# The low halves of the feed-forward weights made in 32 pieces, in the order of use, from other staging buffers

**Profiler page.** One profiled execution on the slowest core, in us unless ns is written; L12 is line 12 of the kernel. 1 busy time (PEld: TensorE's weight loads), 2 busy tenths in 40 slices (PEclk: granted clock), 3 DMA queues, 4 the chain that ended last, 5 costly groups with the idle time before them and its releaser, 6 DMA issues.

```text
span 718.2 us, 11921 instructions
## 1 busy us (share of the span) xinstructions
PE 640.4 (89%) x3756; PEld 531.3 (74%) x3756; DVE 542.0 (75%) x1430; ACT 317.9 (44%) x577; POOL 297.4 (41%) x213
## 2 busy tenths in 40 slices
PE   0578999999998989889898998979798999999998
PEld 0566888988887866666575766656687889889887
DVE  3999869779887358687877969786789767596662
ACT  3453533524433534655555565553452524435222
POOL 4255472555623532323423332332035644643542
PEclk9999999999998998999999999998999999999999
DMA  9102000000000000000000000000000000000000
GB/s 341 68 1 68 0 1 1 0 0 0 2 1 1 1 0 1 1 1 2 0 0 0 0 0 0 0 0 1 1 0 1 2 30 0 0 29 0 29 0 30
DMA packets 6964, 11.06 MB, mean 15 GB/s; under 512 B 1041, under 2 KB 5905, under 8 KB 6545
## 3 DMA queue, kind: packets, MB, share of 16 engines
q1 hardware_dynamic: 6928, 10.63, 4.1%
HBM read 8.53 MB, written 2.10 MB: 15 GB/s over the span
## 4 chain that ended last, share of the span: by engine, by line
PE 54%; DVE 24%; issue 13%; ACT 5%; POOL 2%; SPq 1%; DVEq 1%; ACTq 0%; POOLq 0%
PE bank L1418 35%; PE bank L1564 16%; PE bank L1424 4%; DVE work L802 3%; DVE work L844 1%; DVE x L874 1%; DVE work L597 1%; DVE equal L573 1%; DVE rs L431 1%; DVE equal L581 1%; DVE work L479 1%; DVE work L585 1%; DVE rs L427 1%; DVE equal L570 1%; ACT work L1174 1%
## 5 line engine op out<-in xcount | busy, mean ns | idle before, releaser
L1290 POOL TENSOR_TENSOR workr<-work,workr 128x512 fp32r<-128x512 f32 x64 | 100.4, 1569 | 173.0 <-ACT workr L990 173.0
L1418 PE MATMUL bank<-workr,wg 128*128 (+1 forms) x384 | 101.6, 400 | 3.2 <-DVE work L597 3.2
L1564 PEld LDWEIGHTS bank<-wd,workr 128*128 128x128 f32 x768 | 99.9, 191 | 5.4 <-POOL workr L1290 0.8
L1564 PE MATMUL bank<-wd,workr 128*128 128x256 f32 x768 | 102.8, 283 | 0.0
L1418 PE MATMUL bank<-workr,wu 128*128 (+1 forms) x384 | 98.9, 393 | 0.0
L1424 PE MATMUL bank<-cst,work 128*128 128x128 f32 (+1 forms) x368 | 58.6, 284 | 43.5 <-DVE work L479 25.2
L990 ACT ACTIVATE workr<-work 128x512 fp32r<-128x512 f32 x64 | 40.4, 631 | 110.0 <-DVE work L597 56.5
L1424 PEld LDWEIGHTS bank<-cst,work 128*128 128x128 f32 (+1 forms) x368 | 43.4, 146 | 61.7 <-issue 40.3
L1418 PEld LDWEIGHTS bank<-workr,wu 128*128 128x128 f32 x384 | 73.4, 191 | 15.9
L1418 PEld LDWEIGHTS bank<-workr,wg 128*128 128x128 f32 x384 | 69.8, 193 | 15.7 <-DVE work L597 3.7
L597 DVE SCALAR_TENSOR_TENSOR work<-work,bank 128x512 f32<-128x512 f32 x64 | 43.7, 683 | 49.6 <-PE bank L1418 23.6
(11 more groups left out here) (151 smaller groups left out, 1172.9 us busy)
## 6 DMA issues: line engine op xcount, KB each, us to landing
x<-in_u SPq DMA_DIRECT2D x4, 512.0 KB, 6.8
out<-x SPq DMA_DIRECT2D x3, 512.0 KB, 3.0
work<-in_wu SPq DMA_DIRECT2D x1, 1024.0 KB, 5.9
work<-in_wg SPq DMA_DIRECT2D x1, 1024.0 KB, 8.0
work<-in_wd SPq DMA_DIRECT2D x1, 1024.0 KB, 11.8
work<-in_win SPq DMA_DIRECT2D x1, 640.0 KB, 3.6
work<-in_de SPq DMA_DIRECT2D x1, 512.0 KB, 10.6
work<-in_ue SPq DMA_DIRECT2D x1, 512.0 KB, 11.4
```

What stands on the lines that cost most here:

```text
L1290: gp.tensor_tensor(gus[:, LO, n % 2, :], gu[:, n % 2, :], gus[:, HI, n % 2, :].bitcast(fp32), ALU.subtract)\
L1418: last = nc.tensor.matmul(out, lhsT, rhs, start=n == 0, stop=n == len(pairs) - 1)
L1564: last = nc.tensor.matmul(o, lhsT, rhs, start=u % NU == 0 and m == 0 and g % 2 == 0, stop=u == NU - 1 and m == 2, skip_group_check=True)
```

**Timings so far.**

| what | value |
|---|---|
| time, median of 3 runs | 715.59 us (712.74 to 715.64) |
| the profiled execution: its own time, and its span | 720.03 us, 718.2 us |
| busy, share of the span | PE 89%, VectorE 75%, ScalarE 44%, GpSimd 41% |
| chain that ended last | PE 54%, VectorE 24%, issue 13%, ScalarE 5%, GpSimd 2% |
| VectorE busy, 40 to 60 us / 60 to 80 us | 18.81 us / 19.17 us of 20 |
| PE busy, 0 to 20 / 20 to 40 / 40 to 60 / 60 to 80 us | 0.00 / 12.77 / 17.02 / 15.82 us of 20 |
| PE busy, 100 to 120 us and each 20 us to 220 us | 20.00 us of 20 |
| VectorE work before the first normalization ends | 25.05 us |
| first gated product on VectorE (L597) starts | 40.52 us |
| low half of de on GpSimd | 2.39 us from 47.34 us |
| low half of ue on GpSimd | 2.40 us from 53.91 us |

**Computes.**

```python
x = x + 0.5 * ffn(layernorm(x)); x = x + attn(layernorm(x)); x = x + 0.5 * ffn(layernorm(x))   # x: 2048 x 256

def ffn(hidden_states, W_q, keys, down_embed, up_embed, gate_w, up_w, down_w):
    queries = (hidden_states @ W_q).reshape(2, n, 64)
    routing = jnp.einsum('tnd,tdk->tnk', queries, keys)
    scores2, idx2 = jax.lax.top_k(routing, 8)
    ...                                       # the 8 best of the 8 x 8 sums: scores, indices
    de, ue = down_embed[indices], up_embed[indices]
    ew = jnp.einsum('nh,nkh->nk', x, de)
    ew = jax.nn.silu(ew) * jax.nn.softmax(scores, axis=-1)
    experts_states = jnp.einsum('nk,nkh->nh', ew, ue)
    mlp = jax.nn.silu(x @ gate_w) * (x @ up_w) @ down_w
    return mlp + experts_states
```

**Modification.**

- The whole weights are staged elsewhere: wq in a buffer of the routing, wg in the expert units' buffers, wu in the place of their coefficients, wd in that of the last block's transposed tokens, de and ue at the end of the work buffer.
- The low halves of wg, wu, wd, de and ue are made by GpSimd in 32 instructions of 128x256 (8, 8, 8, 4 and 4), in the order in which the units use them; the first seven start after the first two blocks are normalized, the others come between the low halves of the units' own results.
- TensorE waits, before each product and accumulation of the first block, for the piece that it uses. ScalarE makes the high halves of de and ue later, and waits for the last piece of wd before it writes the last block's transposed tokens.
- VectorE no longer waits for weights, and normalizes the fourth block after the second unit's step instead of before it.
- In the first layer the two blocks of the hardware loop are written out.

```diff
-        stage, at = {}, after_norm
-        for name, t in (("wq", wq), ("wu", wu), ("wg", wg), ("wd", wd), ("de", de), ("ue", ue)):
-            n = t.shape[2] * t.shape[3]
-            if name == "wd":
-                assert at <= after_routing
-                at = after_routing
-            stage[name] = work[0:t.shape[0], at:at + n]
-            at += n
-        assert at <= WORK["work"]
+        hT_words = 2 * KD * BT
+        staged = nc.alloc_sbuf_tensor_at("staged", [P, WORK["workr"]], fp32, offset=base)
+        coefs_at = BLOCKS * hT_words + 2 * NEXP
+        end = WORK["work"] - KD * NEXP - EC * DM
+        assert end >= used["ffn", "work"] and KD * INTER <= 4 * BT
+        stage = {"wq": work[:, after_routing - GT * NEXP:after_routing - GT * NEXP + KD * P],
+                 "wg": work[:, after_routing:after_routing + KD * INTER],
+                 "wu": staged[:, coefs_at:coefs_at + KD * INTER],
+                 "wd": staged[:, (BLOCKS - 1) * hT_words:(BLOCKS - 1) * hT_words + FC * DM],
+                 "de": work[:, end:end + KD * NEXP],
+                 "ue": work[:, end + KD * NEXP:end + KD * NEXP + EC * DM]}
...
-        SPLITS = [("wq", wq, "v"), ("wu", wu, "p"), ("wg", wg, "p"), ("wd", wd, "p"), ("de", de, "p"), ("ue", ue, "p")]
+        SPLITS = [("wq", wq, "v"), ("wg", wg, "p"), ("wu", wu, "p"), ("wd", wd, "p"), ("de", de, "p"), ("ue", ue, "p")]
+        LO_AT = {0: (("wg", 0), ("wu", 0), ("wg", 1), ("wu", 1), ("wg", 2), ("wu", 2), ("wd", 0)),
+                 1: (("wg", 3), ("wu", 3), ("wd", 1), ("wd", 2)), 2: (("wg", 4), ("wu", 4), ("wd", 3), ("wd", 4)),
+                 3: (("wg", 5), ("wu", 5), ("wd", 5), ("wd", 6)), 4: (("wg", 6), ("wu", 6), ("wd", 7)),
+                 5: (("wg", 7), ("wu", 7)), 6: (("de", 0), ("de", 1), ("ue", 0)),
+                 7: (("de", 2), ("ue", 1)), 8: (("de", 3), ("ue", 2)), 9: (("ue", 3),)}
+        LO_DONE = {piece: n + 1 for n, piece in enumerate(itertools.chain(*LO_AT.values()))}
...
-            for name in ("wq", "wu", "wg"):
+            for name in ("wq", "wg", "wu"):
...
                 factors("odd")
-                if L == 0:
-                    wait_split(dve, SPLITS[:3])
 
                 step(0, 0, S)
-                for n in (2, 3):
-                    dve.wait_ge(S["hps"], nth((n - 1) * KD))
-                    normalized(NORDER[n] * GT, xn[:, n % 2, :, :], GT, S["xn"])
+                dve.wait_ge(S["hps"], nth(KD))
+                normalized(NORDER[2] * GT, xn[:, 0, :, :], GT, S["xn"])
                 step(1, 0, S)
+                dve.wait_ge(S["hps"], nth(2 * KD))
+                normalized(NORDER[3] * GT, xn[:, 1, :, :], GT, S["xn"])
                 routing(0, S, 0)
                 routing(0, S, 1)
                 step(2, 0, S)
@@ -751,16 +763,15 @@
...
                 if L == 0:
-                    wait_split(dve, SPLITS)
-                trips = BLOCKS - 2 if L == 0 else BLOCKS - 1
-                with dve.Fori(0, trips) as i:
-                    ch.enter(i, ROUTE + (GT if L == 0 else 0))
-                    ffn_block(i, S, True, L)
-                    ch.leave(trips)
-                if L == 0:
+                    for i in range(BLOCKS - 2):
+                        ffn_block(i, S, True, L)
                     ffn_block(BLOCKS - 2, S, True, L, front_early)
                     ffn_block(BLOCKS - 1, S, False, L, front_late)
                 else:
+                    with dve.Fori(0, BLOCKS - 1) as i:
+                        ch.enter(i, ROUTE)
+                        ffn_block(i, S, True, L)
+                        ch.leave(BLOCKS - 1)
                     ffn_block(BLOCKS - 1, S, False, L)
...
                 if L == 0:
-                    split_hi(SPLITS[3:])
-                    wait_split(act, SPLITS[:3])
+                    split_hi(SPLITS[3:4])
                 step(0, 0, S)
                 scores(0, S, 1)
                 step(1, 0, S)
@@ -1070,18 +1080,24 @@
                 transposed_hi(2)
                 step(3, 0, S)
                 query(2)
+                if L == 0:
+                    split_hi(SPLITS[4:5])
                 step(4, 0, S)
+                if L == 0:
+                    wait_lo(act, ("wd", FC - 1))
                 transposed_hi(3)
                 query(3)
+                if L == 0:
+                    split_hi(SPLITS[5:6])
                 step(5, 0, S)
                 if L == 0:
-                    wait_split(act, SPLITS)
-                with act.Fori(0, BLOCKS - 2 if L == 0 else BLOCKS - 1) as i:
-                    ffn_block(i, S, True)
-                if L == 0:
+                    for i in range(BLOCKS - 2):
+                        ffn_block(i, S, True)
                     ffn_block(BLOCKS - 2, S, True, front_early)
                     ffn_block(BLOCKS - 1, S, False, front_late)
                 else:
+                    with act.Fori(0, BLOCKS - 1) as i:
+                        ffn_block(i, S, True)
                     ffn_block(BLOCKS - 1, S, False)
...
-            def ffn_block(i, S, more, first=False, late=(), front=None, last=False):
+            def weights_lo(pieces):
+
+                where = {name: (n + 1, t) for n, (name, t, _) in enumerate(SPLITS)}
+                for name, n in pieces:
+                    number, t = where[name]
+                    pool.wait_ge(w_hi, number)
+                    lo_half, hi_half = t[:, LO], t[:, HI].bitcast(fp32)
+                    whole = stage[name].rearrange("p (a b) -> p a b", b=t.shape[3])
+                    at = (slice(None), slice(None), slice(P * n, P * (n + 1))) if name in ("wg", "wu", "de") else (slice(None), n)
+                    gp.tensor_tensor(lo_half[at], whole[at], hi_half[at], ALU.subtract).then_inc(w_lo["p"], 1)
+
...
-                    if u in late:
-                        split_lo(pool, gp, "p", SPLITS[u + 2:u + 3], u + 2)
+                    if fresh:
+                        weights_lo(LO_AT.get(u, ()))
...
                 if L == 0:
                     constants()
-                    split_lo(pool, gp, "p", SPLITS[:3], 0)
-                    split_lo(pool, gp, "p", SPLITS[3:4], 3)
-                ffn_block(0, ffn_s[L], True, True, (2, 3) if L == 0 else ())
+                    pool.wait_ge(ffn_s[0]["xn"], nth(2 * GT))
+                ffn_block(0, ffn_s[L], True, True, L == 0)
...
-                if L == 0:
-                    wait_split(pe, SPLITS[:3])
                 products(0, 0, S, True)
...
                 if L == 0:
-                    wait_split(pe, SPLITS[:4])
                     pe.wait_ge(prep, PREPARED)
                 accumulate(0, 0, S)
...
                 if L == 0:
-                    wait_split(pe, SPLITS)
-                with pe.Fori(0, BLOCKS - 2 if L == 0 else BLOCKS - 1) as i:
-                    ffn_block(i, S, True)
-                if L == 0:
+                    for i in range(BLOCKS - 2):
+                        ffn_block(i, S, True)
                     ffn_block(BLOCKS - 2, S, True, front_early)
                     ffn_block(BLOCKS - 1, S, False, front_late)
...
+                if S is ffn_s[0] and isinstance(i, int) and u + i * NU < NU:
+                    wait_lo(pe, ("wd" if kind == "F" else "ue", n))
...
+                if S is ffn_s[0] and isinstance(i, int) and u + i * NU < NU:
+                    wait_lo(pe, *((("wg", n), ("wu", n)) if kind == "F" else (("de", n),)))
...
```

More of the change, by code:

```diff
@@ L15 @@
 from contextlib import ExitStack
+import itertools
 SEQ, DM, P = 2048, 256, 128
@@ L343, in split_lo_halves, with wait_lo, wait_lo_attention @@
                 last.then_inc(w_lo[by], 1)
-        def wait_split(eng, weights):
-            for by, s in w_lo.items():
-                eng.wait_ge(s, len([w for w in weights if w[2] == by]))
+        def wait_lo(eng, *pieces):
+            eng.wait_ge(w_lo["p"], max(LO_DONE[piece] for piece in pieces))
+        def wait_lo_attention(eng, n):
+            eng.wait_ge(w_lo["p"], len(LO_DONE) + n)
         @block.sync
@@ L381, in _ @@
             sync.wait_ge(w_hi, len(SPLITS))
-            wait_split(sync, SPLITS)
+            sync.wait_ge(w_lo["v"], 1)
+            sync.wait_ge(w_lo["p"], len(LO_DONE))
             sync.wait_ge(ffn_s[0]["hps"], nth(BLOCKS * KD))
@@ L656, in front_early @@
                 elif u == NU:
-                    wait_split(dve, SPLITS + SPLITS_A[:2])
+                    wait_lo_attention(dve, 2)
                     while most.n < most.count:
@@ L1312, in constants, with ffn_block @@
                 gp.memset(state[:, :], 0.0).then_inc(prep, 1)
-            def ffn_block(i, S, more, first=False, late=(), front=None, last=False):
+            def weights_lo(pieces):
[7 more added lines that the diff above has]
+                    gp.tensor_tensor(lo_half[at], whole[at], hi_half[at], ALU.subtract).then_inc(w_lo["p"], 1)
+            def ffn_block(i, S, more, first=False, fresh=False, front=None, last=False):
                 for u in range(NU):
@@ L1489, in ffn @@
```

(6 more changed lines are left out.)

**After the run.** The kernel now needs 0.76% more time.

| what | before | after |
|---|---|---|
| time, median (5 runs each) | 715.46 us (712.74 to 715.64) | 721.77 us (719.32 to 722.58) |
| ratio to before | | 1.0076, 95% interval 1.0049 to 1.0104 |
| profiled execution, span | 718.2 us | 720.7 us |
| first normalization ends on VectorE | 25.05 us | 18.56 us |
| gated product of the second unit starts on VectorE | 44.68 us | 33.73 us |

The kernel is slower by 0.8%, and yet its early part is faster. The chain of waits of the changed kernel, 0 to 130 us (start us, duration us, engine, tile, line), has lost its three long operations: the first two, of the layernorm's factors (varc, rs), take 0.18 and 0.17 us where the earlier trace rows has 2.50 and 4.42 us, and the third isn't on the chain any more. From 43.86 to 70.78 us the chain now lies on GpSimd and on waits there (L1306 makes low halves of a unit's own results, L1339 is a piece).

A forecast was written before the change was run, and what follows sets the result against it. VectorE was taken to set the pace until about 80 us, and TensorE to be full afterwards. A saving of 13.2 us less about 5 given back left 8 us, near 707 us, range 701 to 713.

The forecast's parts named there:

- three long operations: Eight-column operations on VectorE's early chain, 2.50, 4.42 and 4.45 us, read as held by GpSimd's wu, wg and wd low halves.
- VectorE sets the pace until 80 us: Early part: VectorE bounds until about 80 us, then TensorE is full, so time saved on VectorE's early chain shortens the end.
- Some 2.4 us more are saved in the routing: VectorE operations inside GpSimd's low halves of de and ue: held the same way, some 2.4 us more to save.
- The two operations: VectorE's 1.83 us L511 inside de's low half and a like one inside ue's, said to hold some 2.4 us.
- The pieces between the units give back 4.5 to 6.5 us: Seventeen GpSimd pieces beside VectorE's routing, 13.6 us of GpSimd time: a third to a half charged as loss.
- The charge: Loss expected from seventeen pieces between the units while VectorE is over 90% busy: 4.5 to 6.5 us.
- the 13.2 us of the prediction's sum: Total saving expected on VectorE: 10.8 us from three long operations and some 2.4 us from two more.
- ScalarE is no new bound, and TensorE's waits for single pieces are short: First block: ScalarE loses de's and ue's high halves before the first unit; TensorE's units outlast the pieces beside them.
- Written-out blocks change little, as TensorE was full across the loop: First layer's looped blocks: writing them out was expected to change little, TensorE being full there; no size given.
- The strongest way to the other side: Rival: VectorE pays all 25 later pieces, 20 us against 13.2 saved, about 722 us; slower was given 0.08.

**Why the prediction was wrong.**

The prediction said 707 us and faster; the kernel took 721.77 us against 715.46. The main cause is VectorE's hardware loop in the state-space layer, which the change doesn't edit. Writing out two blocks on VectorE moved that loop to another place in the program, and at each of its two turns VectorE then stands 5.11 and 5.12 us without a releaser, with three instruction packets on the DMA around each (342 to 349 us, 411 to 420 us); before, it stood 0.43 and 0.40 us. With what follows, the turns cost 6.1 and 5.6 us in the profiled executions. Three runs show it. 64 idle instructions (semaphore increments that nothing waits for) at VectorE's start brought the changed kernel to 0.9957 of the kernel before. The loop of the first layer put back on VectorE alone brought it to 0.9943. The blocks written out on VectorE alone, in the kernel before and without any pieces, brought that one to 1.0118. So the place of the loop costs about 1.2% (1.0076 over 0.9957), some 8.5 us.

Point by point:

- *VectorE sets the pace until 80 us, and three long operations on its chain, 10.8 us too long, are held by GpSimd's long low halves.* The reading of the three operations held. The two that no low half runs beside any more fell to 0.18 and 0.17 us; the third fell to 0.74 us beside one piece of 0.74 us, and ended with it. The lead on VectorE was 9.68 us at the first unit. The Trainium skill, page "SBUF — State Buffer", section "Who interferes with whom", has VectorE and GpSimd share one pair of ports, which an instruction that uses it holds to its end; the ends of the three operations, within 0.1 us of GpSimd's, agree. The pace itself moved: in the changed kernel the chain of waits from 43.86 to 70.78 us lies on GpSimd and on waits there, and with 25 of the 32 pieces cut to two columns it has no GpSimd in that stretch.
- *Some 2.4 us more are saved in the routing.* The two operations did shrink (from 1.92 and 1.44 us to 0.41 and 0.46 us), but no lead came of it: from the second to the seventh unit it only shrank.
- *The pieces between the units give back 4.5 to 6.5 us.* The lead fell by 5.2 us between the second and the seventh unit (10.95 to 5.76). With 25 pieces cut to two columns the seventh unit came 3.9 us earlier, a part of which may be the higher clock of that run. The charge was about right (it was to be up to half of GpSimd's 13.6 us on 17 pieces, which is 6.8 and not 6.5), but it has to be set against the 9.68 us saved at the first unit and not the 13.2 us of the prediction's sum. The lead that is left is 5.65 us and not 8, and with the loop at a good place the medians keep 0.4 to 0.6% of it (0.9957 and 0.9943), 3 to 4 us, which is about 712 us and not 707.
- *ScalarE is no new bound, and TensorE's waits for single pieces are short.* None of TensorE's waits up to 100 us is for a piece. But ScalarE stood 3.11 us for the last piece of wd before it wrote the last block's transposed tokens, ahead of TensorE's next product; that this wait cost lead isn't shown, as VectorE's own operations ahead of that product ended at the same time.
- *Written-out blocks change little, as TensorE was full across the loop.* This step failed. It looked at the loop that was written out and at the engine that was full there, and not at the next loop of another engine, whose place it moved. Nor is TensorE full there: in the kernel before it is busy 16.58 us of 20 from 340 to 360 us, so VectorE's stands could reach the end. The Trainium skill, page "Runtime: NRT & Kernel Launch", section "Instruction fetch mechanics", says that a taken branch to a page of instructions outside the small window on the chip makes the sequencer fetch that page before it goes on. The trace agrees: 3 instruction packets within 342 to 349 us, none at the same turn once 64 instructions were put ahead of the loop.
- *The strongest way to the other side: VectorE pays all 25 pieces, about 722 us.* The time came out there by another cause. Cutting the pieces gave 3.9 us of lead, not 20, and with every piece in place and VectorE's first loop put back the kernel was faster than before.

Not settled: with 37 idle instructions at VectorE's start the kernel before shows stands of 2.93 and 3.01 us, 28 packets like the changed kernel, and only 1.0073 in time; what sets the length of a stand wasn't tried. Nor did a run show which block of instructions is fetched, or for which engine.

**What to carry to other kernels.**

Before a loop is written out, or any instructions are added ahead of another loop on the same engine, look at the later loops of that engine: compare the idle time before the first instruction of the body, and the packets of the instruction queue, before and after. If a turn grows from 0.4 to 5 us without a releaser, put the first loop back, or shift the program with instructions where the engine waits anyway, and look whether its first work starts later by it. Long GpSimd instructions beside a chain of small VectorE operations are worth moving: that part gave 9.68 us of lead at the first unit, of which 5.65 us was left behind the stage where the pieces ran beside a busy VectorE.

**What the runs showed of the hardware.**

- 64 semaphore increments that do no work made a kernel of 722 us about 1.2% faster, by where the code behind them lies. The same loop turned in 0.40 to 0.48 us at three placements and in 2.9 to 5.1 us at three others.
- A stand of VectorE costs more than itself. TensorE waited 4.57 us at the first, its granted clock over the 20 us around a stand was 0.83 and 0.88 on average (1 is the level of 2.4 GHz, 0.5 that of 1.2 GHz), and the lead lost at a turn was 6.1 and 5.6 us for stands of 5.11 and 5.12 us.
- A piece of 256 columns on GpSimd takes 0.69 us at its shortest, against 4.5 us for 2048 columns in one instruction, so 8 pieces take 5.5 us. Beside VectorE's large routing operations a piece took 1.7 us. A piece of two columns, 0.2 us elsewhere, took 1.18 us there and ended within 0.1 us of VectorE's operation, so the holding goes both ways.
